# Second attention of a two-layer transformer: masks placed and halves of maxima and sums crossed by ScalarE, sums added by GpSimd, new order of work

## The diff under test

For units 2 to 7 ScalarE copies the mask into the PSUM bank, and TensorE only adds the scores. For the maxima of units 3 to 7 and the sums of units 1 to 7, ScalarE copies the lower half of the partitions to the upper half of another tile and the upper to the lower; the combination is then one operation over 128 partitions, on VectorE for the maxima and on GpSimd for the sums. Combination and reciprocal become entries of their own in VectorE's list. The lists of four engines are ordered anew; the long ones are cut here to their parts behind the fourth unit.

```diff
+        M_SWAPPED = range(3, NU)
+        S_SWAPPED = range(1, NU)
 # TensorE, scores(u)
+                o = 4 + u % 2
                 if u >= 2:
-                    e.wait_ge(sT_done, u - 1)
-                elif u == 0:
-                    e.wait_ge(xa_res, NT)
+                    e.wait_ge(mask_placed, u - 1)
                 else:
-                    e.wait_ge(lo2_done, 2)
-                MM(bank(o)[:, 0:LQ], id16[:], mask16[:, 1 if s == 0 else 0, :], start=True, stop=False, skip_group_check=True)
+                    if u == 0:
+                        e.wait_ge(xa_res, NT)
+                    else:
+                        e.wait_ge(lo2_done, 2)
+                    MM(bank(o)[:, 0:LQ], id16[:], mask16[:, 1 if s == 0 else 0, :], start=True, stop=False, skip_group_check=True)
 # TensorE's list, from the last scores on
             scores(7)
+            outputs(4)
+            out1(3)
+            out1(4)
             outputs(5)
-            out1(4)
             turn1(0)
+            out1(5)
+            up1(0)
             outputs(6)
-            out1(5)
+            for n in range(1, 4):
+                up1(n)
+            outputs(7)
             out1(6)
-            up1(0)
-            outputs(7)
-            up1(1)
-            up1(2)
             out1(7)
-            for n in range(3, 8):
+            pair_bias(2)
+            for n in range(4, 7):
                 up1(n)
-            for n in PAIR_BANKS:
-                pair_bias(n)
+            down1(0, 0, 2)
+            down1(0, 2, 4)
+            pair_bias(3)
             e.wait_ge(sT_done, NU)
             down_bias(1)
             turn1(1)
-            down1(0, 0, 2)
-            down1(0, 2, 4)
-            for n in range(4):
+            up1(7)
+            for n in range(0, 7):
                 up1_last(n)
             down1(0, 4, 6)
-            for n in range(4, 8):
-                up1_last(n)
+            up1_last(7)
             down1(0, 6, 8)
 # ScalarE
+            def place_mask(u):
+                e.wait_ge(sT_done, u - 1)
+                act.copy(bank(4 + u % 2)[:, 0:LQ], mask16[:, 1 if u < GP1 else 0, :]).then_inc(mask_placed, 1)
+            def swap(dst, src, u, done):
+                act.copy(dst[0:64, u % 2, :], src[64:P, u % 2, :])
+                act.copy(dst[64:P, u % 2, :], src[0:64, u % 2, :]).then_inc(done, 1)
+            def swap_max(u):
+                e.wait_ge(mx_done, u + 1)
+                if M_SWAPPED.index(u) >= 2:
+                    e.wait_ge(mb_done, u - 1)
+                swap(mswap, smax, u, mswap_done)
+            def swap_sums(u):
+                e.wait_ge(sm_done, u + 1)
+                swap(sswap, ssum, u, sswap_done)
 # ScalarE's list, middle of the attention
+            move_outputs(1)
+            swap_sums(3)
+            place_mask(6)
+            move_outputs(2)
+            exps(4)
+            move_heads(9)
+            swap_max(5)
+            place_mask(7)
+            swap_sums(4)
+            swap_max(6)
+            exps(5)
 # VectorE
+            def max_both(u):
+                if u in M_SWAPPED:
+                    e.wait_ge(mswap_done, M_SWAPPED.index(u) + 1)
+                    dve.tensor_tensor(mboth[:, u % 2, :], smax[:, u % 2, :], mswap[:, u % 2, :], ALU.max).then_inc(mb_done, 1)
+                else:
+                    e.wait_ge(mx_done, u + 1)
+                    both_parts(mboth, smax, u, ALU.max, mb_done)
 # denominators(u)
-                e.wait_ge(sm_done, u + 1)
-                both_parts(sboth, ssum, u, ALU.add, sb_done)
+                if u not in S_SWAPPED:
+                    e.wait_ge(sm_done, u + 1)
+                    both_parts(sboth, ssum, u, ALU.add, sb_done)
+            def reciprocals(u):
                 e.wait_ge(sb_done, u + 1)
                 dve.reciprocal(sboth[:, u % 2, :], sboth[:, u % 2, :]).then_inc(rc_done, 1)
 # VectorE's list, the second half of the units
             turn_back(3)
+            turn_max(6)
+            reciprocals(4)
+            ternary(6)
+            denominators(5)
             turn_back(4)
-            turn_max(6)
-            denominators(5)
+            max_both(6)
+            turn_max(7)
+            reciprocals(5)
             denominators(6)
+            max_both(7)
             turn_back(5)
             after_out1(0)
-            turn_max(7)
+            minus_max(e, dve, 7)
+            reciprocals(6)
             ln_norm(e, 3, 0)
+            denominators(7)
+            split_low(e, 1, 0)
             turn_back(6)
-            minus_max(e, dve, 7)
-            split_low(e, 1, 0)
-            denominators(7)
+            reciprocals(7)
             turn_back(7)
-            ternary(6)
+            split_pair(e, 0, 0)
             ternary(7)
-            split_pair(e, 0, 0)
+            split_pair(e, 0, 1)
             after_out1(1)
-            split_pair(e, 0, 1)
 # GpSimd
+            def sum_both(u):
+                e.wait_ge(sswap_done, S_SWAPPED.index(u) + 1)
+                pool.tensor_tensor(sboth[:, u % 2, :], ssum[:, u % 2, :], sswap[:, u % 2, :], ALU.add).then_inc(sb_done, 1)
```

More of the change, by code:

```diff
@@ L187, in build @@
         sboth = cut(2 * NM).rearrange("p (r n) -> p r n", r=2)
+        mswap = cut(2 * NM).rearrange("p (r n) -> p r n", r=2)
+        sswap = cut(2 * NM).rearrange("p (r n) -> p r n", r=2)
+        M_SWAPPED = range(3, NU)
+        S_SWAPPED = range(1, NU)
         osum = sb("osum", [P, GN])
@@ L314, in build @@
         mb_done = sem("mb_done")
+        mswap_done = sem("mswap_done")
+        mask_placed = sem("mask_placed")
+        sswap_done = sem("sswap_done")
         sub_done = sem("sub_done")
@@ L892, in scores @@
                 e.wait_ge(tr_moved, n + 1)
+                o = 4 + u % 2
                 if u >= 2:
-                    e.wait_ge(sT_done, u - 1)
-                elif u == 0:
-                    e.wait_ge(xa_res, NT)
-                else:
-                    e.wait_ge(lo2_done, 2)
-                o = 4 + u % 2
-                MM(bank(o)[:, 0:LQ], id16[:], mask16[:, 1 if s == 0 else 0, :], start=True, stop=False, skip_group_check=True)
+                    e.wait_ge(mask_placed, u - 1)
+                else:
+                    if u == 0:
[3 more added lines that the diff above has]
+                    MM(bank(o)[:, 0:LQ], id16[:], mask16[:, 1 if s == 0 else 0, :], start=True, stop=False, skip_group_check=True)
                 for q in range(NQB):
@@ L1175, in _ @@
             scores(3)
+            project(8)
+            project(9)
+            turn_heads(6)
+            outputs(0)
             values(2)
[L1177 to L1181, removed]
+            turn_heads(7)
+            out1(0)
+            turn_heads(8)
             scores(4)
             outputs(1)
-            for n in range(2):
-                turn_heads(n + 8)
-                out1(n)
             scores(5)
+            project(10)
             outputs(2)
+            turn_heads(9)
+            out1(1)
             scores(6)
+            out1(2)
             turn_heads(10)
-            for n in range(2, 4):
-                outputs(n + 1)
-                out1(n)
+            outputs(3)
             scores(7)
+            outputs(4)
+            out1(3)
+            out1(4)
             outputs(5)
-            out1(4)
             turn1(0)
+            out1(5)
+            up1(0)
             outputs(6)
-            out1(5)
+            for n in range(1, 4):
+                up1(n)
+            outputs(7)
             out1(6)
-            up1(0)
-            outputs(7)
-            up1(1)
-            up1(2)
             out1(7)
-            for n in range(3, 8):
+            pair_bias(2)
+            for n in range(4, 7):
                 up1(n)
-            for n in PAIR_BANKS:
-                pair_bias(n)
+            down1(0, 0, 2)
+            down1(0, 2, 4)
+            pair_bias(3)
             e.wait_ge(sT_done, NU)
@@ L1212, in _ @@
             turn1(1)
-            down1(0, 0, 2)
-            down1(0, 2, 4)
-            for n in range(4):
+            up1(7)
+            for n in range(0, 7):
                 up1_last(n)
             down1(0, 4, 6)
-            for n in range(4, 8):
-                up1_last(n)
+            up1_last(7)
             down1(0, 6, 8)
-            for n in range(NPAIR):
-                down1(1, 2 * n, 2 * n + 2)
+            down1(1, 0, 2)
+            down1(1, 2, 4)
+            down1(1, 4, 6)
+            down1(1, 6, 8)
         @block.scalar
@@ L1484, in _ @@
             move_x(1)
+            place_mask(2)
             move_heads(5)
             exps(1)
+            place_mask(3)
+            swap_sums(1)
+            move_heads(6)
+            move_outputs(0)
             exps(2)
-            move_outputs(0)
-            move_heads(6)
+            swap_max(3)
+            move_heads(7)
+            place_mask(4)
+            swap_sums(2)
             move_values(2)
[L1491 to L1495, removed]
+            place_mask(5)
```

(93 more changed lines are left out.)

## The computation

```python
x = x + L0_attn(layernorm(x)); x = x + L0_ffn(layernorm(x))      # 16 heads of 16; ternary weights, sigmoid gate, 704 wide
# second attention: 32 heads of 64, 8 key heads, RoPE, a causal window of 32 keys back
scores = jnp.einsum('bhqd,bhkd->bhqk', q, k) * scale
masked = (jnp.abs(i - j) > WIN // 2) | (j > i)
scores = jnp.where(masked[None, None], -jnp.inf, scores)
attn = jax.nn.softmax(scores, axis=-1)
out = jnp.einsum('bhqk,bhkd->bhqd', attn, v)
x = x + out.reshape(B, S, H * D) @ wo.T
# last: ternary weights, exact gelu, 256 -> 1024 -> 256
x = x + gelu(layernorm(x) @ w1_q.T + b1) @ w2_q.T + b2
```

## The kernel as it stood

| | |
|---|---|
| median of 3 runs | 189.89 us |
| the profiled execution's own time | 189.86 us |
| its span on the slowest core | 188.1 us (all cores 186.7 to 188.1) |
| PE (TensorE) busy | 175.5 us, 93% |
| DVE (VectorE) busy | 151.9 us, 81% |
| ACT (ScalarE) busy | 101.6 us, 54% |
| POOL (GpSimd) busy | 111.5 us, 59% |
| granted TensorE clock, mean by core | 0.998 to 1.0 |

### Profiler output for the unedited kernel

The page is one execution under the profiler, slowest core; times in us unless marked ns, Lnnn a source line. Parts: engine busy times, 40 slices in busy tenths (PEclk is TensorE's granted clock), DMA queues, the critical chain, the costliest instruction groups (busy, mean ns, idle before and its releaser), DMA issues.

```text
span 188.1 us, 4521 instructions; the slowest of 8 cores (186.7 to 188.1 us)
## 1 busy us (share of the span) xinstructions
PE 175.5 (93%) x1697; PEld 105.4 (56%) x1697; DVE 151.9 (81%) x324; ACT 101.6 (54%) x234; POOL 111.5 (59%) x122
## 2 busy tenths in 40 slices
PE   7989977999999998999999999999999897999994
PEld 2447732454545544445555554765555676888772
DVE  6599879978797876579788898639999999887674
ACT  2147764579899769868484824333305322434440
POOL 6388410099999999960543629987376774613200
DMA  4829999999400000000000000221000220000001
GB/s 108 223 53 256 263 280 331 321 299 336 149 0 3 2 0 3 0 0 3 0 3 0 5 0 0 52 44 21 17 0 10 48 47 2 0 3 0 0 0 56
DMA packets 13684, 13.83 MB, mean 74 GB/s; under 512 B 5632, under 2 KB 12000, under 8 KB 13408
## 3 DMA queue, kind: packets, MB, share of 16 engines
q1 hardware_dynamic: 12960, 13.03, 24.9%
q10 hardware_dynamic: 704, 0.52, 1.1%
HBM read 12.24 MB, written 0.26 MB: 66 GB/s over the span
## 4 chain that ended last, share of the span: by engine, by line
POOL 28%; DVE 25%; PE 25%; issue 6%; ACT 1%; POOLq 0%; DVEq 0%; ACTq 0%
POOL work L1917 6%; POOL t L1915 6%; POOL t L1919 5%; PE psum L822 4%; PE psum L789 3%; PE psum L938 3%; PE psum L757 3%; DVE mneg L1520 3%; PE psum L744 2%; DVE area L1675 2%; DVE area L1673 2%; DVE mneg L1596 2%; DVE area L1653 2%; POOL area L1924 2%; PE psum L698 2%
## 5 line engine op out<-in xcount | busy, mean ns | idle before, releaser
L1304 ACT ACTIVATE area<-psum 128x320 f32<-128x320 f32 (+1 forms) x96 | 42.2, 496 | 9.9 <-PE psum L744 8.5
L1596 DVE TENSOR_REDUCE mneg<-psum 128x1 f16<-128x1024 f32 x31 | 37.1, 1220 | 9.5 <-PE psum L698 9.5
L744 PE MATMUL psum<-area 128*128 128x320 f16 (+1 forms) x96 | 27.7, 330 | 0.7 <-ACT area L1304 0.4
L757 PE MATMUL psum<-area 128*32 128x160 f32 (+1 forms) x512 | 22.3, 292 | 0.1
L698 PE MATMUL psum<-area 128*128 128x512 f16 x62 | 18.5, 381 | 0.2 <-DVE mneg L1520 0.2
L1915 POOL TENSOR_SCALAR t<-area,thr 128x1408 f16<-128x1408 f32 (+2 forms) x4 | 12.1, 3034 | 10.2 <-DVE thr L1531 10.1
L757 PEld LDWEIGHTS psum<-area 128*32 128x32 f32 x512 | 12.7, 109 | 9.2 <-issue 5.9
L744 PEld LDWEIGHTS psum<-area 128*128 128x128 f16 x96 | 9.0, 97 | 15.6 <-ACT area L1304 8.2
L1932 POOL TENSOR_TENSOR area<-area 128x512 f32<-128x512 f32 (+1 forms) x11 | 13.9, 1268 | 6.2 <-DVE area L1653 5.0
L938 PE MATMUL psum<-wo_s,area 128*128 128x256 f32 x64 | 15.1, 381 | 0.2 <-ACT area L1349 0.2
L515 POOL TENSOR_TENSOR area<-area 128x512 f32<-128x512 f32 x8 | 8.4, 1048 | 11.6 <-DVE area L1689 11.6
(11 more groups left out here) (154 smaller groups left out, 412.8 us busy)
## 6 DMA issues: line engine op xcount, KB each, us to landing
wq_s<-wq SPq DMA_DIRECT2D x1, 2048.0 KB, 12.2
area<-f1w SPq DMA_DIRECT2D x2, 1024.0 KB, 19.5
wo_s<-wo SPq DMA_DIRECT2D x1, 2048.0 KB, 23.6
area<-w SPq DMA_DIRECT2D x2, 704.0 KB, 8.3
area<-x_in SPq DMA_DIRECT2D x4, 256.0 KB, 7.5
area<-vals SPq DMA_DIRECT2D x32, 32.0 KB, 1.9
area<-w SPq DMA_DIRECT2D x1, 640.0 KB, 10.8
wk_s<-wk SPq DMA_DIRECT2D x1, 512.0 KB, 8.2
```

The costliest lines, as they stand in the source:

```text
L744: MM(bank(score_bank(step, part))[:, 0:heads * group_size(step)], KT[:, j, kt * P:(kt + 1) * P], q, start=True, stop=True).then_inc(st_rea ...
L757: last = MM(psum[QD * h:QD * h + QD, 7, 0:n], V0[:, kt, GJ[r][1], :], prob0[:, step % PR, h * n:(h + 1) * n], start=(kt == 0), stop=(kt == ...
L1304: act.activation(prob0[:, step % PR, part * n:(part + 1) * n], bank(score_bank(step, part))[:, 0:n], ACT.Exp, scale=float(D0) ** -0.5).the ...
L1596: dve.tensor_reduce(mneg[:, which:which + 1], psum[:, b:b + 2, :], AX.XY, ALU.max, negate=True).then_inc(max_done, 1)
```

## Measured

Run time went down by 0.54%.

| | before | after |
|---|---|---|
| median of 20 runs | 190.03 us | 189.06 us |
| ratio of after to before | | 0.9946, 95% interval 0.9929 to 0.9962 |
| span, slowest core of the profiled execution | 188.1 us | 187.3 us |
| DVE busy | 151.9 us | 147.3 us |
| ACT busy | 101.6 us | 109.7 us |

The kernel is faster by 0.97 us by the medians, 0.5%; 1.6 us were forecast. VectorE lost 4.6 us of busy time and the span, from the first to the last instruction on the slowest core, lost 0.8 us.

A forecast was written before the change was run, and what follows sets the result against it. The prediction took VectorE to bound the second attention: 2.6 us gained up to the last transpose, less 0.8 us behind it and 0.2 us in the tail, gave 1.6 us, so 188.3 us, between 187.0 and 189.9.

The forecast's parts named there:

- VectorE sets the pace of the second attention: Second attention: VectorE busy 7.69 of 8.00 us in two neighbouring stretches, ScalarE under 2.5 us, so ScalarE can take work.
- combinations and the reductions ahead of them: Second attention: 19 half-height combinations at 0.19 us leave VectorE, 3.6 us, plus about 1.7 us of waiting.
- ternary piece: VectorE's busy part: one piece of the ternary weights comes back onto it, costing 1.2 us.
- up to the last transpose: Second attention: VectorE's last transpose, at 171.53 us before the change, comes about 2.6 us earlier.
- tail: Tail: moved biases, early down products and late eighth up product cost about 0.2 us net.
- the new order mostly covers the handovers; I allow 1.5 us: Way through ScalarE and GpSimd: copies, addition and handovers add waits, mostly covered by the new order; 1.5 us allowed.
- both last projections stand behind it and 0.8 us is lost: Behind the last transpose: both last output projections follow it, one more of 1.8 us before the end; 0.8 us lost.
- Mostly not on the chain: TensorE: it loses six mask products of about 0.32 us, which mostly do not lie on the chain.
- The way to the other side: ScalarE's in-order queue delays exponentials and masks, half a microsecond in six units: 190.6 us; chance of slower by over 0.2%: 0.14.

## Afterwards

### Why the direction was right and the gain was forecast too large

**Main cause.** The gain is what is left of two large effects that need each other. Taking the partition halves of maxima and sums off VectorE is worth 6.0 us in the new lists: with the halves put back and all else kept the kernel took 195.11 us instead of 189.06. The new lists cost 5.5 us by themselves (5.1 of them in the span): with only the order changed it took 195.41 us, against 189.94 before. Nor is the move a gain alone: with the halves moved and the old lists kept it took 196.96 us, against 190.40. There VectorE stood 9.1 us waiting for the combined halves, right behind its reductions; the new order puts other work in between, and 0.23 us of these waits are left. In the span the two add up, -6.0 + 5.1 = -0.9 us, against 0.8 us measured.

**What bounds the kernel.** "VectorE sets the pace of the second attention" was right: 7.69 of 8 us busy before, and 6 us more time when the halves were put back.

The terms of the forecast and what the two traces show, in us. Every operation of VectorE is counted from its start to the start of the next, without the waits, which have a line of their own:

| term | forecast | measured |
|---|---|---|
| combinations and the reductions ahead of them | -5.3 | -7.5 |
| ternary piece | +1.2 | +1.8 |
| VectorE's waits | +1.5 | +2.3 |
| normalisation of the next layer norm | none | +0.7 |
| other short pauses and stalls | none | +0.9 |
| up to the last transpose | -2.6 | -1.8 |
| start of the units | none | +0.1 |
| last transpose to the attention's residual | +0.8 | +1.1 |
| tail | +0.2 | -0.2 |
| all | -1.6 | -0.8 |

That the sum came within 1 us is in part luck: the relief was too small by 2.2 us and the costs too small by about 3 us.

**What came off VectorE.** Forecast: 19 operations of 0.19 us and 1.7 us of stalls. Measured: the combinations went from 8.0 to 2.5 us busy, with their gaps 6.3 us less. The other 1.2 us lie at the reductions: a combination started 0.72 us after the start of its 128x512 reduction, an operation that did not use the result mostly 0.60 us after it. The forecast had no term for that.

**The ternary piece** (a part of the last feed-forward's weights, made by VectorE inside the units and no longer behind them). It ran beside GpSimd's normalisation, and its second operation took 1.42 us instead of 0.75.

**The step that failed: "the new order mostly covers the handovers; I allow 1.5 us".** VectorE's waits from the start of the attention's units to its last transpose grew from 1.9 to 4.2 us, 2.3 us. Hardly any of it is the wait for a copied half (0.23 us): it is 1.45 us for scores from TensorE and 0.94 for the layer norm's two handovers, while the waits for exponentials fell by 0.27. The latency of the new handovers was not the cost, position in four in-order lists was: before, the layer norm's same two handovers had other work beside them and cost no wait. The same normalisation, now placed beside GpSimd's work, took 1.13 us instead of 0.41, a term that the forecast put at nothing. With the order alone changed the waits grew from 1.9 to 3.5 us, and this growth with the ternary piece and the layer norm makes 4.1 of the 4.3 us by which the last transpose came later.

**Behind the last transpose.** The step "both last projections stand behind it and 0.8 us is lost" was right in kind: 1.1 us lost, 5.90 us from the last transpose to the attention's residual instead of 4.82. The forecast spoke of 16 matmuls of these two projections ahead of the transpose; it was eight, the others belonged to the projection before. Its term, one projection of 1.8 us more behind the transpose, is right all the same.

**The tail.** Forecast 0.2 us worse, measured 0.24 better: from that residual to the end 11.51 us instead of 11.75. No run took its parts apart.

**Masks.** "Mostly not on the chain" was right in the span: with the masks put back on TensorE the last transpose stood at 169.91 us against 169.89, 0.1 us later when counted from the start of the units. In time it was another matter: that kernel took 189.89 us, against 189.94 for the kernel before (ratio 0.9993), so nearly all of the measured gain was gone. Of the 0.8 us between it and the kernel after, 0.6 us lie outside the span of the instructions, and why is unexplained. So the account above explains the gain in the span; that it shows in the measured time too hangs on the masks' move in a way that no run explains.

**The way to the other side**, ScalarE's in-order queue holding back exponentials and heads, did not happen here (the waits for exponentials fell from 0.71 to 0.44 us), but it is real: with the old lists it stopped TensorE for 3.1 us, and with the ternary piece back behind the last transpose an exponential that ScalarE makes behind a copy was waited for 0.98 us.

**How far the relief carries.** 5.5 us of combinations back on VectorE cost 6.0 us; 1.8 us more taken off, by the ternary piece put back behind the units, gave 0.4. The kernel after stands where VectorE, TensorE (no gap from 144 to 152 us) and the handovers end nearly together, so the next microsecond off VectorE is worth about a fifth of one, by that one trial.

### What to carry to other kernels

Time a move of work and the reordering that it needs each alone as well as together, since neither has a worth of its own: here the move cost 6.6 us in the old lists and gained 6.0 in the new ones, and the new lists alone cost 5.5. When small operations leave the bottleneck engine through two other engines, put independent work between producer and user, and check whatever stands behind the new entries in the helpers' in-order lists. Two-input operations of 0.17 us on VectorE are dear beside long GpSimd operations, and are the first to move away.

### What the runs showed of the hardware

**A small VectorE operation waited out the rest of a GpSimd operation.** VectorE and then GpSimd, in the kernel with the new lists alone:

```profile
139.85 0.17 DVE L1700 TENSOR_TENSOR area<-area 64x16 f32<-64x16 f32 x1
140.03 0.98 DVE L1701 TENSOR_TENSOR area<-area 64x16 f32<-64x16 f32 x1
```

```profile
139.94 1.05 POOL L515 TENSOR_TENSOR area<-area 128x512 f32<-128x512 f32 x1
```

The first of two equal operations took 0.17 us, the second, begun 0.09 us behind GpSimd's, ended with it. The Trainium skill, "SBUF — State Buffer", section "SBUF: two separate sides", calls the port pair that the two engines share an exclusive lock held for the whole instruction; this row agrees.

**TensorE's clock.** In the kernel with the new lists alone the granted clock fell to a mean of 0.63 behind a stretch of 8 us in which TensorE, waiting for VectorE, was busy for 4.34; in the kernel with the halves moved and the old lists it fell to 0.57 behind 3 us with no matmul (one trace each). With the slow clock eight projection matmuls took 2.66 and 3.12 us instead of 1.97 and 1.89. Where VectorE starved TensorE, the time was thus paid for twice.

**Small pieces elsewhere.** A 64x16 copy on ScalarE took 0.20 us and a 128x16 addition on GpSimd 0.22 us; the way from a reduction's end through two copies, the addition and the handovers back to VectorE took 0.78 us at best, where VectorE's own pair takes 0.43 us from the reduction's end to the reciprocal's start.

**Time outside the span.** It was 1.8 us for five of these kernels and the one before, and 2.4 us for the two with the new lists and all masks on TensorE; the cause is open.
